# A selective scan whose product with C is split between VectorE and GpSimd

**Profile.** How to read it: one execution, slowest core, us unless ns; L and a number is a source line. 1 busy time by engine, 2 the same in 40 slices (tenths; PEclk the granted TensorE clock), 3 DMA queues, 4 the chain that set the end, 5 groups by cost and what they waited for, 6 DMA issues and landing times. The chain is left out here.

```text
span 956.2 us, 15226 instructions
## 1 busy us (share of the span) xinstructions
PE 811.3 (85%) x5078; PEld 504.5 (53%) x5079; DVE 485.2 (51%) x1067; ACT 328.7 (34%) x699; POOL 250.2 (26%) x224
## 2 busy tenths in 40 slices
PE   6889667899999999996957787887964699999994
PEld 5645444466666666664513232474544366666663
DVE  2977966222222222227699999356696322222224
ACT  3543211222222222221566566343321233333330
POOL 0006611111111111201066667043340122222210
PEclk9999759899999999998779999987997799999997
DMA  9533010004342452006500000000001166101004
GB/s 387 217 149 118 3 45 16 17 23 154 110 154 77 165 194 91 22 17 217 214 1 0 0 1 1 1 1 0 3 3 45 67 208 222 63 33 33 33 23 143
DMA packets 18253, 78.11 MB, mean 82 GB/s; under 512 B 2432, under 2 KB 9600, under 8 KB 12704
## 3 DMA queue, kind: packets, MB, share of 16 engines
q1 hardware_dynamic: 13792, 65.44, 18.7%
q0 software_dynamic: 4416, 12.06, 3.8%
HBM read 68.32 MB, written 9.18 MB: 81 GB/s over the span
## 5 line engine op out<-in xcount | busy, mean ns | idle before, releaser
L390 PE MATMUL ps<-big 128*128 (+1 forms) x554 | 251.0, 603 | 5.2 <-ACT big L931 3.6
L390 PE MATMUL ps<-big,fm 128*128 x736 | 166.7, 380 | 1.4 <-ACT fm L950 0.8
L390 PEld LDWEIGHTS ps<-big 128*128 128x128 f32 x554 | 103.4, 194 | 121.1 <-issue 121.1
L390 PEld LDWEIGHTS ps<-big,fm 128*128 128x128 f32 x736 | 136.3, 190 | 18.5 <-issue 1.9
L1169 POOL DMA_INDIRECT token_y<-rows,dest x46 | 45.4, 987 | 354.4 <-DVE rows L1488 354.4
L1185 POOL TENSOR_TENSOR fm<-rows,big 128x1024 f32<-128x1024 f32 x32 | 76.0, 2375 | 62.1 <-DVE fm L1709 27.9
L955 ACT ACTIVATE fm<-ps,eb_now 128x128 f32<-128x128 f32 x184 | 52.7, 370 | 113.3 <-PE ps L605 113.3
L1476 DVE TENSOR_SCALAR big<-ps 128x512 f32<-128x512 f32 x46 | 31.8, 691 | 117.1 <-PE ps L390 117.1
L1488 DVE COPY rows<-ps 128x256 f32<-128x256 f32 x46 | 19.5, 425 | 125.4 <-PE ps L390 125.4
L943 ACT ACTIVATE big<-big 128x512 f32<-128x512 f32 x46 | 29.0, 629 | 154.4 <-DVE big L1476 154.4
L1709 DVE TENSOR_TENSOR_SCAN fm<-ps,fm 128x512 f32<-128x512 f32 x64 | 74.8, 1209 | 3.6 <-ACT ps L1058 0.8
(11 more groups left out here) (235 smaller groups left out, 1086.4 us busy)
## 6 DMA issues: line engine op xcount, KB each, us to landing
big<-moe_gu SPq DMA_DIRECT2D x8, 2048.0 KB, 8.1
big<-moe_dn SPq DMA_DIRECT2D x16, 1024.0 KB, 5.1
big<-x SPq DMA_DIRECT2D x8, 1024.0 KB, 13.0
big<-moe_up SPq DMA_DIRECT2D x8, 1024.0 KB, 5.0
fm<-token_y SPq DMA_DIRECT2D x8, 512.0 KB, 5.5
l_c<-l_w SPq DMA_DIRECT2D x1, 3106.0 KB, 26.5
sorted_x<-rows SPq DMA_DIRECT2D x4, 512.0 KB, 2.9
ga_c<-ga_w SPq DMA_DIRECT2D x1, 1912.5 KB, 31.9
```

The lines of the kernel that those rows point to most:

```text
L390: return nc.tensor.matmul(o, a, b, start=start, stop=stop_, **kw)
```

**Starting point.**

| what | value |
|---|---|
| time, median of 3 runs | 956.18 us (953.75 to 961.23) |
| the profiled execution: its own time | 958.27 us |
| the profiled execution: span of the trace | 956.2 us |
| busy in the whole span: TensorE, VectorE, ScalarE, GpSimd | 811.3, 485.2, 328.7, 250.2 us |
| stretch 484 to 600 us (116 us, nearly all the scan): TensorE, VectorE, ScalarE, GpSimd | 87.60, 111.25, 68.70, 78.24 us |
| the same stretch: granted TensorE clock, share of full speed | 0.94 |

**Reference program.**

```python
dt = softplus(dt @ dt_w.T + dt_b)
A = -exp(A_log)
def step(h, inp):
    dt_t, B_t, C_t, u_t = inp
    dA = exp(dt_t[..., None] * A)
    h = dA * h + (dt_t * u_t)[..., None] * B_t[:, None, :]
    y = einsum('bdn,bn->bd', h, C_t)
    return (h, y)
```

**Modification.** Of every C row, the last 256 of 1024 tokens are now copied by ScalarE out of PSUM into one of two SBUF tiles, and GpSimd multiplies the last 256 columns of the states by that copy. VectorE multiplies the first 768 columns, out of PSUM as before, and waits for ScalarE's copy first. ScalarE makes the copy of round i-1 after the decay of round i and ahead of the copy of B; GpSimd makes the product of round i-2 after the product dt*u*B of round i. The semaphore of the products now counts two per round, and that of the copies counts B and C copies in one order.

```diff
+        DVE_C = 3 * TOK // 4
+        c_last = [big[:, tail + TOK + c:tail + TOK + c + TOK - DVE_C] for c in (0, TOK - DVE_C)]
...
+        def b_copies(i):
+            return i + 1 if i <= 2 else 2 * i - 1
+        def c_copies(i):
+            return min(2 * i + 4, KD * NS + 1 + i)
...
             for i in range(KD * NS):
                 if i:
-                    pe.wait_ge(c_used, i)
+                    pe.wait_ge(c_times, 2 * i)
                     spread(NS + i % NS, C_ALL, c_spread)
...
+            def copy_c(i):
+                act.wait_ge(c_spread, i + 1)
+                if i >= 2:
+                    act.wait_ge(c_times, 2 * (i - 1))
+                nc.scalar.copy(c_last[i % 2], ps[:, C_ALL + 1, DVE_C - HALF:HALF]).then_inc(bc_copied, 1)
...
                 if i == 0:
                     copy_b(1)
+                else:
+                    copy_c(i - 1)
                 if i + 2 < KD * NS:
                     copy_b(i + 2)
+            copy_c(KD * NS - 1)
...
+            def times_c(i):
+                pool.wait_ge(bc_copied, c_copies(i))
+                pool.wait_ge(scanned, 2 * i + 2)
+                if i >= 2:
+                    pool.wait_ge(y_summed, i - 1)
+                nc.gpsimd.tensor_tensor(hC[:, i % 2, DVE_C:], hs[:, i % 2, DVE_C:], c_last[i % 2], ALU.mult).then_inc(c_times, 1)
...
                 nc.gpsimd.tensor_tensor(dBu[:, i % 2, :], dtu[:, i // NS, :], b_all[i % 2], ALU.mult).then_inc(b_used, 1)
+                if i >= 2:
+                    times_c(i - 2)
+            times_c(KD * NS - 2)
+            times_c(KD * NS - 1)
...
             def times_c(i):
                 dve.wait_ge(scanned, 2 * i + 2)
                 dve.wait_ge(c_spread, i + 1)
+                dve.wait_ge(bc_copied, c_copies(i))
                 if i >= 2:
                     dve.wait_ge(y_summed, i - 1)
-                nc.vector.tensor_tensor(hC[:, i % 2, :], hs[:, i % 2, :], ps[:, C_ALL:C_ALL + 2, :].rearrange("p b n -> p (b n)"), ALU.mult).then_inc(c_used, 1)
+                nc.vector.tensor_tensor(hC[:, i % 2, 0:DVE_C], hs[:, i % 2, 0:DVE_C],
+                                        ps[:, C_ALL:C_ALL + 2, :].rearrange("p b n -> p (b n)")[:, 0:DVE_C], ALU.mult).then_inc(c_times, 1)
```

More of the change, by code:

```diff
@@ L272, in tower @@
             sem(n) for n in ("dt_filled", "dt_abs", "dt_log", "dt_relu", "dt_ready", "dtu_ready", "a_exp", "a_ready"))
-        xd_split, b_spread, b_copied, c_spread, decay, b_used, c_used, scanned, y_summed = (
-            sem(n) for n in ("xd_split", "b_spread", "b_copied", "c_spread", "decay", "b_used", "c_used", "scanned", "y_summed"))
+        xd_split, b_spread, bc_copied, c_spread, decay, b_used, c_times, scanned, y_summed = (
+            sem(n) for n in ("xd_split", "b_spread", "bc_copied", "c_spread", "decay", "b_used", "c_times", "scanned", "y_summed"))
         y_ready, mx_ready, zr_filled, zr_done, qk_cols, u_filled, u_done = (
@@ L754, in sum_states @@
             def sum_states(i):
-                pe.wait_ge(c_used, i + 1)
+                pe.wait_ge(c_times, 2 * (i + 1))
                 n = i % NS
@@ L780, in _ @@
             for i in (1, 2):
-                pe.wait_ge(b_copied, i)
+                pe.wait_ge(bc_copied, b_copies(i - 1))
                 spread(i, B_ALL, b_spread)
@@ L784, in _ @@
                 if i:
-                    pe.wait_ge(c_used, i)
+                    pe.wait_ge(c_times, 2 * i)
                     spread(NS + i % NS, C_ALL, c_spread)
                 if i + 3 < KD * NS:
-                    pe.wait_ge(b_copied, i + 3)
+                    pe.wait_ge(bc_copied, b_copies(i + 2))
                     spread((i + 3) % NS, B_ALL, b_spread)
@@ L1039, in _ @@
             act.wait_ge(b_spread, 1)
-            nc.scalar.copy(b_all[0], ps[:, B_ALL:B_ALL + 2, :].rearrange("p b n -> p (b n)")).then_inc(b_copied, 1)
+            nc.scalar.copy(b_all[0], ps[:, B_ALL:B_ALL + 2, :].rearrange("p b n -> p (b n)")).then_inc(bc_copied, 1)
             for dk in range(KD):
@@ L1047, in copy_b @@
                     act.wait_ge(b_used, i - 1)
-                nc.scalar.copy(b_all[i % 2], ps[:, B_ALL:B_ALL + 2, :].rearrange("p b n -> p (b n)")).then_inc(b_copied, 1)
+                nc.scalar.copy(b_all[i % 2], ps[:, B_ALL:B_ALL + 2, :].rearrange("p b n -> p (b n)")).then_inc(bc_copied, 1)
+            def copy_c(i):
[3 more added lines that the diff above has]
+                nc.scalar.copy(c_last[i % 2], ps[:, C_ALL + 1, DVE_C - HALF:HALF]).then_inc(bc_copied, 1)
             later = "p (b s) -> p b s"
@@ L1177, in _ @@
             rstd(0, 1)
+            def times_c(i):
[4 more added lines that the diff above has]
+                nc.gpsimd.tensor_tensor(hC[:, i % 2, DVE_C:], hs[:, i % 2, DVE_C:], c_last[i % 2], ALU.mult).then_inc(c_times, 1)
             for i in range(KD * NS):
-                pool.wait_ge(b_copied, i + 1)
+                pool.wait_ge(bc_copied, b_copies(i))
                 if i < 2:
@@ L1704, in scan @@
                 if i >= 2:
-                    dve.wait_ge(c_used, i - 1)
+                    dve.wait_ge(c_times, 2 * (i - 1))
                 for half in range(2):
```

**Outcome.** Run time went down by 0.64%.

| | before | after |
|---|---|---|
| time, median of 20 runs each | 956.31 us (952.01 to 961.40) | 950.09 us (945.06 to 954.66) |
| ratio, 95% interval | | 0.9936 [0.9918, 0.9954], 6.1 us |
| span of the profiled execution | 956.2 us | 948.6 us (950.43 us as timed) |
| scan stage, first scan to the end of the last addition of the sums | 120.18 us (484.02 to 604.20) | 113.09 us (483.26 to 596.35) |
| VectorE from one product with C to the next | 3.54 us | 3.27 us |

The kernel became 0.6% faster. It lost 7.1 us.

The account below looks back on a forecast made before the run. The prediction took VectorE to set the pace of the scan stage, at 3.54 us a round. From 956.2 us it took off 8.2 for the shorter multiply and added 0.5 exposed at the end: about 948.5 us, range 943 to 957.

Parts of the forecast that it names:

- VectorE paces the rounds: Scan stage: VectorE sets the pace at 3.54 us a round; with 768 columns multiplied the round should take 3.28.
- The added work fits beside it: Scan rounds: GpSimd's 3.08 us fits beside a 3.28 us round, ScalarE's 0.4 us copy in its 1.37 us wait.
- GpSimd has some 0.2 us to spare: Scan rounds: GpSimd's 2.35 us plus a 256-column product taken as 725 ns, 3.08 us, leaves some 0.2 for wake-ups.
- GpSimd's products stretch when both engines are busy: Scan rounds: at 3.19 + 0.73 = 3.92 us GpSimd paces, costing 12 us, ending at 968; slower by over 1%: 0.12.
- 0.5 us is exposed after the last round: After the last scan round: only there do the copy and GpSimd's product stand exposed, about 0.5 us.
- Thirty-two rounds give back 8.2 us: Scan stage: VectorE's multiply, 257 ns shorter per 256 columns, gives back 8.2 us over thirty-two rounds.

Follow-up runs that it names:

- second series: Last two runs, with their own runs of before: changed kernel unchanged, 949.97 us against 956.72; added work without the cut, 955.47 us against the same 956.72.

**Why the prediction was right, and where a step of it was off.**

The forecast was 948.5 us with 943 to 957, a gain of 7.7 us: 8.2 from VectorE's shorter multiply, less 0.5 after the last round. The range reached above the time before, so that the time fell into it says little; the scan stage and its rounds say more. Measured were 950.09 us, 6.1 us less than before by the ratio, and 7.1 us less in the scan stage.

- **VectorE paces the rounds: right, and the main cause of the gain.** With the cut alone (VectorE multiplies 768 columns and nobody the rest) the stage took 113.08 us, with the whole change 113.09, with neither 120.18. VectorE's multiply fell from 1196 to 931 ns and the round from 3.54 to 3.27 us, where 3.28 had been forecast.
- **The added work fits beside it: right.** With ScalarE's copies and GpSimd's products done for nothing while VectorE multiplied all columns, the stage took 120.47 and 120.66 us, 0.3 to 0.5 above before, and the regular round stayed at 3.54; what grew was the end, from the last spread of C on, by 0.44 us. The copy took 372 ns (0.4 estimated) and GpSimd's product 729 ns (725 taken).
- **GpSimd has some 0.2 us to spare: right.** It waits 0.23 to 0.24 us per round for VectorE. With half of the columns moved to it that slack is gone: VectorE waits 0.62 us for it in a regular round, the round is back at 3.54 us and the stage at 119.24.
- **GpSimd's products stretch when both engines are busy, up to 3.19 us (the way to a slower kernel): did not happen.** The median of the big product stayed at 2351 ns. The one long product, in the kernel before as in the one after, stands ahead of the first scan, beside a VectorE product of two SBUF tiles (last section).
- **0.5 us is exposed after the last round: right for VectorE, too much for the stage.** The last two products with C start 2.20 us apart, and 1.69 without the added copy and product. But TensorE was still adding up the product of the round before when the last one came; its additions of the two took 3.77 instead of 3.60 us, and the end of the stage came only 0.17 us later.
- **Thirty-two rounds give back 8.2 us: this step failed in its size.** A round, from one product with C to the next, gives 0.265 us, a little more than the 0.257 taken. But only 27 of the 31 rounds gave it, 7.14 us together. From the start of the last product but one to the end of the stage the gain was 0.09 us (6.73 to 6.64), because TensorE's additions set the end there: with the cut alone the last spread of C to the end took the same 5.48 us as before, so the shorter last product gave nothing. And the rounds 2, 3 and 19, each the second or third of a block, together grew by 0.14 us. That makes the 7.1 us of the stage. In these three VectorE waits for the decay and not for its own work. After the first product of the second block, for example, TensorE had stood idle for 2.37 us; its granted clock was 1.00 until 544.5 us, 0.50 from 545 to 548 us (the lower of its two levels, 1.2 GHz) and 1.00 again from 548.5 us. Rows of the kernel after, TensorE first, then VectorE two rounds later:

```profile
544.39 1.39 PE L400 MATMUL ps<-xd_parts,sel 128*128 128x512 bf16 x4 [2.37 <-DVE fm L1747]
545.57 3.27 PE L400 MATMUL ps<-fm,tok_c 128*128 128x512 f32 x4
```

```profile
551.45 2.34 DVE L1739 TENSOR_TENSOR_SCAN fm<-ps,fm 128x512 f32<-128x512 f32 x2 [0.57 <-ACT ps L1074]
```

The spreads took 1.39 instead of 1.04 us and the sums 3.27 instead of 1.88; the copies in ScalarE wait for the spreads, the decay stands behind the copies, and VectorE for it. Before the change TensorE fell to the same 0.50 at that point (550 to 552.5 us), but the 3.54 us round covered the delay in round 19 and it cost nothing. With the cut alone that round is as long (3.76 us), so it is VectorE's higher pace and not the added copy that lets the delay through. That the clock is the cause is argued from the rows: no run held it up.

The time itself, 6.1 us, differs from the stage's 7.1 by less than the interval of the ratio (4.4 to 7.8 us). The same kernel's first scan moved by 5.3 us between two executions with another granted clock ahead of it, so these medians can't tell the two apart. In the second series, sorted by the clock granted over the whole execution, the change took 6.7 us less than before among the runs at 0.926 or more (947.2 against 953.9) and 8.7 us less among those at 0.924 or less (950.6 against 959.3, though at 0.920 to 0.924 against 0.918 to 0.920): on both sides of the stage's 7.1.

**What to carry to other kernels.**

Where one engine's rows followed each other without a wait, a cut there was worth its own length per round (265 ns), and work moved to the others was free while each still had idle time in every round; read their slack beforehand and stop where the next engine's rows close up. Count only the rounds that this engine really paces: at the start of a pipeline and after a change of block another engine may still end the wait, and what is saved there only lengthens it. Behind the last round, ask which engine ends the stage: here it was TensorE, so neither VectorE's shorter last product nor its later start counted in full. When a change is worth less than the scatter of a run, compare the stage in two traces, compare runs of like granted clock, and run each half of the change alone.

**What the runs showed of the hardware.**

In the scan stage and just ahead of it, GpSimd's and VectorE's products held each other up in one place only, where both read two SBUF tiles. Rows of the kernel after, the timeline of both ahead of the first scan, then GpSimd's line (ns min/median/max):

```profile
477.69 1.23 DVE L1730 TENSOR_TENSOR rows<-rows,x_cols 128x1024 f32<-128x1024 f32 x1
...
478.84 1.22 DVE L1728 TENSOR_TENSOR rows<-rows,fm 128x1024 f32<-128x1024 f32 x1
479.07 3.18 POOL L1211 TENSOR_TENSOR fm<-rows,big 128x1024 f32<-128x1024 f32 x1 [24.56 <-DVE rows L1730]
480.09 3.25 DVE L1730 TENSOR_TENSOR rows<-rows,x_cols 128x1024 f32<-128x1024 f32 x1
```

```profile
L1211 POOL TENSOR_TENSOR fm<-rows,big x32: 2342/2351/3184, 479.1 to 583.4; 128x1024 f32<-128x1024 f32 x32
```

The same VectorE product took 1.23 us alone and 3.25 beside GpSimd's first product, which took 3.18 instead of 2.35. The times look like turns rather than like sharing: VectorE's product at 478.84, of two SBUF tiles as well, kept its 1.22 us (1.21 for the same instruction at 476.45, alone) although GpSimd's began at 479.07; GpSimd's ended 2.19 us after it, and VectorE's next one 1.09 us after GpSimd's. No run tested that reading. The products with C, one operand in PSUM, stayed at 0.93 us with GpSimd running beside them. The Trainium skill ("GPSIMD Engine Reference", Specifications) says that GpSimd shares its SBUF interfaces with VectorE and contends with VectorE instructions that have two SBUF inputs; these rows agree. By that rule VectorE's product would contend with GpSimd if its C lay in SBUF; no run here had it so.
